# A graph attention kernel: queries and the nodes' rows of the mask in one 768-byte record per partition

**Profile.** The page is one execution under the profiler, slowest core; times in us unless marked ns, Lnnn a source line. Parts: engine busy times, 40 slices in busy tenths (PEclk is TensorE's granted clock), DMA queues, the critical chain, the costliest instruction groups (busy, mean ns, idle before and its releaser), DMA issues. The chain is left out here.

```text
span 3375.8 us, 85365 instructions
## 1 busy us (share of the span) xinstructions
PE 2598.7 (77%) x20525; PEld 2215.2 (66%) x20525; DVE 1800.3 (53%) x5708; ACT 1434.4 (42%) x4457; POOL 2013.8 (60%) x2395
## 2 busy tenths in 40 slices
PE   5566899967777777777777885787877777777777
PEld 3444799966666666666666664676766766666655
DVE  5455345535555555555555775455555555555556
ACT  1000344424444444444444453444444444444467
POOL 5400111127777777777777466777777777777713
PEclk6555899978988899889898898888889888888889
DMA  6898332234444444444445465444444444444410
GB/s 204 272 267 244 118 86 81 80 99 116 113 114 112 114 113 114 113 114 113 113 115 104 101 152 133 115 114 112 114 114 114 114 114 113 113 115 113 106 22 26
DMA packets 527894, 407.14 MB, mean 121 GB/s; under 512 B 195972, under 2 KB 495412, under 8 KB 527464
## 3 DMA queue, kind: packets, MB, share of 16 engines
q1 hardware_dynamic: 413544, 282.02, 28.8%
q0 software_dynamic: 64768, 124.04, 15.5%
q10 hardware_dynamic: 49536, 0.55, 0.8%
HBM read 333.73 MB, written 72.56 MB: 120 GB/s over the span
## 5 line engine op out<-in xcount | busy, mean ns | idle before, releaser
L1359 POOL DMA_INDIRECT a_ring<-xg,edge x1792 | 1691.2, 944 | 569.2 <-issue 534.1
L1515 DVE SCALAR_TENSOR_TENSOR acc_all<-acc_all,a_decay,bank 128x130 f32 x1792 | 627.0, 350 | 270.3 <-issue 38.6
L1373 PE MATMUL bank<-ident,a_ring 128*128 128x128 f32 x1792 | 301.5, 292 | 551.8 <-DMA a_ring<-xg,edge 551.0
L1497 DVE TENSOR_REDUCE a_bound<-bank 128x4 f32<-128x512 f32 x448 | 309.8, 691 | 645.2 <-PE bank L1391 644.3
L1373 PEld LDWEIGHTS bank<-ident,a_ring 128*128 128x128 f32 x1792 | 201.0, 147 | 645.6 <-DMA a_ring<-xg,edge 644.2
L1410 PE MATMUL bank<-a_ring,a_weight_t 128*128 128x130 f32 x3584 | 593.2, 320 | 5.9 <-DVE acc_all L1515 5.7
L1410 PEld LDWEIGHTS bank<-a_ring,a_weight_t 128*128 128x128 f32 x3584 | 555.8, 235 | 8.1 <-DVE acc_all L1515 7.9
L1453 ACT ACTIVATE a_x_t<-bank,a_run 128x128 f32<-128x128 f32 x896 | 255.4, 368 | 439.7 <-DVE a_run L1500 438.3
L1391 PE MATMUL bank<-a_x_t,a_query 128*128 128x128 f32 x1792 | 299.9, 318 | 0.0
L1464 ACT ACTIVATE a_weight_t<-bank 128x512 f32<-128x512 f32 x448 | 272.5, 608 | 37.1 <-PE bank L1400 35.6
L1391 PEld LDWEIGHTS bank<-a_x_t,a_query 128*128 128x128 f32 x1792 | 250.3, 216 | 24.9 <-issue 3.5
(11 more groups left out here) (276 smaller groups left out, 4260.4 us busy)
## 6 DMA issues: line engine op xcount, KB each, us to landing
a_query<-rec SPq DMA_DIRECT2D x896, 128.0 KB
c_ring<-in_edge_attr SPq DMA_DIRECT2D x344, 192.0 KB, 3.8
a_ring<-xg,edge POOLq DMA_INDIRECT x1792
rec<-u_q_scores SPq DMA_DIRECT2D x98, 256.0 KB
rec<-p_q_scores SPq DMA_DIRECT2D x98, 256.0 KB
a_shared<-nrows SPq DMA_DIRECT2D x896, 8.5 KB
a_shared<-crows SPq DMA_DIRECT2D x224, 28.0 KB
c_node<-drec ACTq DMA_DIRECT2D x344, 1.5 KB
```

The costliest lines, as they stand in the source:

```text
L1359: pool.indirect_dma_start(out=ring[:, k, t, 0:FEAT], out_offset=None, in_=rows_of[:, :], in_offset=bass.IndirectOffsetOnAxis(ap=tiles_of(k ...
L1373: last = pe.transpose(xt_bank(k)[:, t * P:(t + 1) * P], ring[:, k, t, 0:FEAT], ident[:, :])
L1497: dve.tensor_reduce(bound[:, k, :, STEPS - 1:STEPS].rearrange("q t s -> q (t s)"), score_bank(k), AX.X, ALU.max, negate=True).then_inc(max ...
L1515: dve.scalar_tensor_tensor(here, here, decay[:, k, t:t + 1], sum_bank(t), ALU.mult, ALU.add).then_inc(added, 1)
```

**Starting point.**

- median of 3 runs: 3381.0 us (3380.46 to 3382.45)
- the profiled execution: 3377.41 us, span 3375.8 us
- GpSimd gathers, both attentions: from 736.5 to 3210.1 us
- update stage, 560 to 580 us: TensorE busy 20.00 of 20.00 us, DMA share 0.26
- attention, 1000 to 1600 us: GpSimd busy 453.68, TensorE 460.58 of 600 us, DMA share 0.42
- stage between, 1920 to 1960 us: TensorE 34.30, VectorE 32.72, GpSimd 27.80 of 40 us, DMA share 0.65

**Computes.**

```python
def _tconv(x, src, dst, ea, Wq, bq, Wk, bk, Wv, bv, We, Ws, bs):
    q = (x @ Wq + bq).reshape(n, H, C)
    k = (x @ Wk + bk).reshape(n, H, C)
    v = (x @ Wv + bv).reshape(n, H, C)
    e = (ea @ We).reshape(-1, H, C)
    kj = k[src] + e
    alpha = jnp.einsum('ehc,ehc->eh', q[dst], kj) / jnp.sqrt(jnp.float32(C))
    amax = jax.ops.segment_max(alpha, dst, num_segments=n)
    ex = jnp.exp(alpha - amax[dst])
    denom = jax.ops.segment_sum(ex, dst, num_segments=n)
    w = ex / (denom[dst] + 1e-16)
    msg = (v[src] + e) * w[:, :, None]
    out = jax.ops.segment_sum(msg, dst, num_segments=n).reshape(n, D)
    return out + x @ Ws + bs

recv_agg = segment_sum(edge_attr, dst)
h = relu(concat([recv_agg, x, u]) @ W1 + b1);  x = layernorm(x + h @ W2 + b2)
h = relu(_tconv(x, ..., W*1));  h = relu(_tconv(h, ..., W*2))
out = layernorm(x + h)
```

**Change tried.**

`rec` and `nrows` become one DRAM tensor `asked` with 192 f32 words (768 bytes) a window and partition: 128 words of queries, and in the last 64 words, on partitions 0 to 16, the 128 bf16 of the mask's node rows. The attention stage loads `asked` with one DMA a pair of windows (192 KB) in place of one of 128 KB and one of 8.5 KB. The query stages store the scores with two DMAs for each copy: partitions 0 to 16 with 512 bytes a window (their last 256 bytes are written by the stores of the mask's rows), partitions 17 to 127 with all 768 bytes, whose last 256 are zeros that GpSimd writes to the buffers once a stage. The list of windows, which shared a tile with the node rows, lies in two partitions of the smaller tile and is loaded by two DMAs.

```diff
-    rec = [nc.dram_tensor(f"rec{n}", [P, 2 * NWIN, FEAT], F32).ap() for n in (1, 2)]
-    nrows = [nc.dram_tensor(f"nrows{n}", [KROWS, 2 * NWIN, P], BF16).ap() for n in (1, 2)]
+    asked = [nc.dram_tensor(f"asked{n}", [P, 2 * NWIN, FEAT + P // 2], F32).ap() for n in (1, 2)]
+    nrows = [a[0:KROWS, :, FEAT:FEAT + P // 2].bitcast(BF16) for a in asked]
...
-SCORES_LAND, TERMS_LAND = 16 * 2, 16 * HEADS
+SCORES_LAND, TERMS_LAND = 16 * 4, 16 * HEADS
...
-    return {"scores": sb(f"{name}_scores", [FEAT, GW, FEAT]), "terms": sb(f"{name}_terms", [HR, P]),
+    whole = sb(f"{name}_whole", [FEAT, GW, FEAT + P // 2])
+    return {"whole": whole, "scores": whole[:, :, 0:FEAT], "terms": sb(f"{name}_terms", [HR, P]),
...
 def store_scores(sp, m, layer, group, put, stored):
 
-    here = m["rec"][layer][:, bass.ds(group * 2 * GW, 2 * GW), :].rearrange("p (w d) c -> p w d c", d=2)
+    here = m["asked"][layer][:, bass.ds(group * 2 * GW, 2 * GW), :].rearrange("p (w d) c -> p w d c", d=2)
     for d in (0, 1):
-        sp.dma_start(here[:, :, d:d + 1, :].rearrange("p w d c -> p w (d c)"), put["scores"][:, :, :]).then_inc(stored, 16)
+        for rows, wide in ((slice(0, KROWS), FEAT), (slice(KROWS, P), FEAT + P // 2)):
+            sp.dma_start(here[rows, :, d:d + 1, 0:wide].rearrange("p w d c -> p (w d) c"), put["whole"][rows, :, 0:wide]
+                         ).then_inc(stored, 16)
...
+            for k in (0, 1):
+                pool.memset(put[k]["whole"][:, :, FEAT:FEAT + P // 2], 0.0).then_inc(blank, 1)
...
-        query = sb("query", [P, QS, QUAD, FEAT])
-
-        shared = sb("shared", [P // 4 + 1, 2 * QS, QUAD, P], BF16)
-        codes, nodes = shared[0:KROWS, 0:QS, :, :], shared[0:KROWS, QS:2 * QS, :, :]
+
+        query = sb("query", [P, QS, QUAD, FEAT + P // 2])
+        nodes = query[0:KROWS, :, :, FEAT:FEAT + P // 2].bitcast(BF16)
+
+        shared = sb("shared", [P // 2 + 1, QS, QUAD, P], BF16)
+        codes = shared[0:KROWS, :, :, :]
...
-                    sp.dma_start(query[:, q, here, :], rec[:, bass.ds(w, 2), :]).then_inc(query_in[q], 16)
-                    sp.dma_start(nodes[:, q, here, :], nrows[:, bass.ds(w, 2), :]).then_inc(query_in[q], 16)
+                    sp.dma_start(query[:, q, here, :], asked[:, bass.ds(w, 2), :]).then_inc(query_in[q], 16)
...
-            sp.dma_start(listed[:, :, :, :].rearrange("a x r k -> a (x r k)"),
-                         m["tlist"].rearrange("a x r k -> a (x r k)")).then_inc(list_in, 16)
+            for at, here in zip(lists, (slice(0, 2), slice(2, 3))):
+                sp.dma_start(at.rearrange("a x r k -> a (x r k)"),
+                             m["tlist"][:, here, :, :].rearrange("a x r k -> a (x r k)")).then_inc(list_in, 16)
...
-                    last = pe.matmul(score_bank(k)[:, t, :], query[:, k % QS, t, :], x_t[k % XS][:, t * P:(t + 1) * P],
+                    last = pe.matmul(score_bank(k)[:, t, :], query[:, k % QS, t, 0:FEAT], x_t[k % XS][:, t * P:(t + 1) * P],
```

More of the change, by code:

```diff
@@ L246, in listed_row @@
 def listed_row(nc, eng, listed, r, x, end):
-    here = listed[:, x, bass.ds(r, 1), :].rearrange("a r k -> a (r k)")
+    here = listed[x][:, bass.ds(r, 1), :].rearrange("a r k -> a (r k)")
     _, values = nc.values_load_multi_w_load_instructions(
@@ L1026, in update_stage @@
         NORMED = 5
+        blank = c.enter_context(nc.semaphore("u_blank"))
         def hid_out(k, j):
@@ L1051, in step @@
                     store(w - 1, 1 - k)
+            sp.wait_ge(blank, 2)
             rolled(sp, NW, step)
@@ L1248, in attend_stage @@
     bank, ident, edge = m["bank"], m["ident"], m["edge"]
-    rows_of, rec, nrows, crows, trec, acc_all = (
-        m["xg"][layer], m["rec"][layer], m["nrows"][layer], m["crows"], m["trec"], m["acc_all"])
+    rows_of, asked, crows, trec, acc_all = (m["xg"][layer], m["asked"][layer], m["crows"], m["trec"], m["acc_all"])
     QS, PART = NS // 2, 2
@@ L1265, in attend_stage @@
         ring = sb("ring", [P, NS, QUAD, RW])
-        query = sb("query", [P, QS, QUAD, FEAT])
-        shared = sb("shared", [P // 4 + 1, 2 * QS, QUAD, P], BF16)
-        codes, nodes = shared[0:KROWS, 0:QS, :, :], shared[0:KROWS, QS:2 * QS, :, :]
-        listed = shared[P // 4:P // 4 + 1, :, :, :].rearrange("a k t e -> a (k t e)").bitcast(I32)[
-            :, 0:TCAP // RT * 3 * NS].rearrange("a (x r k) -> a x r k", x=3, k=NS)
+        query = sb("query", [P, QS, QUAD, FEAT + P // 2])
+        nodes = query[0:KROWS, :, :, FEAT:FEAT + P // 2].bitcast(BF16)
+        shared = sb("shared", [P // 2 + 1, QS, QUAD, P], BF16)
+        codes = shared[0:KROWS, :, :, :]
+        lists = [shared[a:a + 1, :, :, :].rearrange("a k t e -> a (k t e)").bitcast(I32)[
+            :, 0:n * TCAP // RT * NS].rearrange("a (x r k) -> a x r k", x=n, k=NS) for a, n in ((P // 4, 2), (P // 2, 1))]
+        listed = [at[:, x, :, :] for at, x in ((lists[0], 0), (lists[0], 1), (lists[1], 0))]
         TURN, SCORE, XS = 4, 3, 4
@@ L1333, in step @@
                 if k % QS == 0:
-                    sp.wait_ge(list_in, 16)
+                    sp.wait_ge(list_in, 32)
                     at.queries = listed_row(nc, sp, listed, at.r * 2 + k // QS, 0, 2 * NWIN - 2)
@@ L1378, in mask_scores @@
                 k = body % NS
-                pe.wait_ge(query_in[k % QS], at.value(2 * 64, 64 * (1 + body // QS)))
+                pe.wait_ge(query_in[k % QS], at.value(2 * 32, 32 * (1 + body // QS)))
                 pe.wait_ge(codes_in[k // PART], at.turns(16, body))
@@ L1533, in _ @@
             dve.wait_ge(ready, 5)
-            dve.wait_ge(list_in, 16)
+            dve.wait_ge(list_in, 32)
             begin = Round(dve, dve.snap(last_tiles(dve, m) * 0))
@@ L1640, in project_stage @@
         put = [query_buffers(sb, f"q{k}") for k in (0, 1)]
+        blank = c.enter_context(nc.semaphore("p_blank"))
         stored = [c.enter_context(nc.semaphore(f"p_stored{k}")) for k in (0, 1)]
```

**Forecast.** GpSimd's gathers were taken to bound the attentions, TensorE the update stage, and store landings to be part of the loop in the stage between. Terms: 0 + 9 = +9 us, predicted 3390 us, range 3379 to 3405.

**Outcome.** New time over old: 1.2351, so slower.

The changed kernel takes 4174.85 us (median; 4172.73 to 4176.49) against 3379.92 us for the kernel before (eight runs of each): a ratio of 1.2351, 95% interval 1.2338 to 1.2365, or 795 us more. The profiled execution has a span of 4171.9 us.

A forecast was written before the change was run, and what follows sets the result against it.

The forecast's parts named there:

- The step that failed: Between the attentions: 227 KB more a group over 16 engines at 17 bytes/ns, 0.8 us; DMA share 0.64 to about 0.85.
- Its parts, 7 to 12 us and 1 us: Query stages: later landings over 49 groups, 7 to 12 us; zeros, split list and longer drain, about 1 us.
- the 9 us: Whole kernel: the predicted net loss, 0 for both attention layers plus 9 us for the query stages.
- The update stage: First query stage: TensorE busy 20.00 of 20.00 us, DMA share 0.26, so the added stores cost 0 us.
- The stage between: Second query stage: landings 0.3 to 0.5 us later, half of that a group, 49 groups: 7 to 12 us lost.
- The attentions: Both attention layers: GpSimd gathers set the pace, about 1.25 us each; fewer, wider SyncE loads change 0 us.
- The way to the other side: Landings hardly longer at share 0.85, pace kept, attention starts and tails 1 to 3 us shorter: 3379 us; faster 0.08.

**Why the prediction was wrong.**

**The main cause.** The forecast was 3390 us; the kernel took 4174.85. The loss is in how the score stores were cut. To leave the mask's rows alone on partitions 0 to 16, each store of 128 partitions became one of 17 and one of 111 partitions, and such stores keep only few of the 16 DMA engines at work: the DMA share was 0.21 and 0.22 in the two stages that store queries. The kernel before, with nothing changed but this cut at partition 17 (same bytes, same layout), took 3946.02 us; with the cut at partition 16 it took 3380.05 us, as the kernel before does. The changed kernel with the same bytes stored in pieces of 32, 96 and 15 partitions (called the mended stores from here on) took 3398.2 us. So the cut is enough for a loss of 566 us in the old layout, and without it 777 of the 795 us are gone in the new one.

**How few engines.** The traces give no engine by number, but their packet records show how many packets are on the way at once. In the changed kernel it was exactly three for 54% of the time from 500 to 1000 us, and hardly ever none. With the cut into 19 and 109 partitions, which took 5286.0 us, it was exactly one for 80% of the time from 600 to 1500 us. With the cut at partition 16 it was ten or more for 64% of the time in the stage between. The single packets were no slower: one of 512 bytes took 27 ns (median) in the update stage of the kernel before and of those with the cuts at 17 and at 19. With the cut at 19, 524 KB took 24.2 to 26.0 us a group, which is 20.2 to 21.6 bytes/ns, about what one engine would carry with such packets back to back (512 bytes in 27 ns are 19 bytes/ns, an estimate).

The Trainium skill, "DMA: Bandwidth & Descriptors", section "Why a DMA increments its semaphore by 16 and not by 1", has a rule by which 17 partitions go to 1 engine and 111 to 3, 19 and 109 to one each, and 16, 112, 32 and 96 to 16. The traces agree: three packets at once, one, and ten or more, as above. By an estimate from that rule, the fullest engine of the changed kernel gets a third of each of two stores of 341 KB, the two stores of 35 KB whole and a sixteenth of the `xg` store, some 301 KB; at 14.4 and 13.2 us a group that is 20.9 and 22.8 bytes/ns. For the kernel before with the cut at 17 the same estimate is 225 KB in 12.5 and 10.4 us, 18.0 and 21.6 bytes/ns. That the same engine carries both stores is read from this fit and not seen, and the fit is looser in the update stage, where SyncE's queue carries the mask rows' stores as well. An uneven cut also makes the second store start at an odd partition. The mended stores have a small one that starts at partition 17, and the loss is gone, which speaks against the start as the cause.

**The step that failed.** The prediction divided the 227 KB added to a group by the rate of 16 engines and got 0.8 us a group and a share of 0.85. (Its parts, 7 to 12 us and 1 us, add up to 8 to 13, not to the 9 us it went on with; beside the loss this is nothing.) The number of bytes was right; that 16 engines would carry them was taken for granted, though the diff changes the outermost dimension of every score store. What had to be priced was the fullest engine, not the mean. The measured share in the stage between went down, from 0.64 to 0.22, while a group went from 3.9 to 13.2 us.

**The update stage.** The prediction put it at 0 us, since TensorE is busy throughout and the DMA share is low. This failed for the same reason. TensorE did set the pace there before (busy 280.00 of 280 us between 420 and 700 us before) with a DMA share of 0.30, which looked like room. A group took 7.5 us; in the changed kernel it took 14.4 us, of which SyncE spent some 13 us issuing stores, so the stage turned from TensorE-bound to DMA-bound, and 344.5 us of the loss arose ahead of the first gather. The engine that waited was VectorE, 270.3 us of 500, for the store of `xg`: not a score store, but one that is issued behind them on the same queue. With the mended stores the stage took 361.7 us for 360.1 between its first and last `xg` store, so 0 was nearly right for the bytes alone.

**The stage between.** The prediction said that it waits for stores to land, and would lose 7 to 12 us to later landings. This was right in part: buffers are filled again only when their stores have landed. But the wait moved. Before, VectorE waited for the small stores of the mask's rows (22.8 us in 180); in the changed kernel ScalarE waits for the score stores, 240.1 us in a window of 300. With the mended stores the stage came out 17.0 us longer (203.6 us for 186.6 between its first and last `xg` store), at a share of 0.80, and there too it was ScalarE that waited, 70.3 us in 150. So the estimate of the share (0.85) was close when its assumption held, and the price put on it was too low. Two more stores alone add nothing here (186.1 us with the cut at 16, for 186.6 before); whether all 17 us are the 227 KB, or some of them the two extra stores of zeros of 15 partitions, was not separated.

**The attentions.** The prediction counted 0 us: GpSimd's gathers set the pace there, so fewer loads save nothing and wider ones cost nothing. This held. From the first gather to the first `xg` store after it, attention 1 takes 1152.3 us before, 1152.2 in the changed kernel and 1152.5 with the mended stores. A gather stays at 944 ns, and the DMA share went from 0.42 to 0.48. So the change had nothing to gain where it was aimed, and its price lies in the stages that write the record.

**The way to the other side.** The prediction's strongest way to a faster kernel, 3379 us, was that the stage between keeps its pace and the attentions start and end faster. It did not come true: the stage did not keep its pace, and neither attention got shorter. From its first to its last gather each of them took about 1117.5 us, before and in the changed kernel.

**What to carry to other kernels.**

Where a diff cuts a DMA by partitions, look at the counts of the pieces, and not only at their bytes: in the stage between, a group whose stores had 17 and 111 partitions took 10.4 us where one with 16 and 112 took 3.9, and moving the cut by one partition was worth 566 us in all. Price a DMA stage by its fullest engine. A low mean DMA share beside waits for landings, with a flat rate, was here the mark of stores that ran on few engines, not of room. And if one load is made out of two, ask first whether the loads set any pace, and what the stores that build the record will cost.

**What the runs showed of the hardware that was not expected.**

- When stores with few engines stand in SyncE's queue, issuing lasts longer, that of other stores too. In the stage between, the issue of an unchanged 64 KB store of 128 partitions took 344 ns (median) before, 3868 ns in the changed kernel, and 9712 ns with the scores cut into 19 and 109 partitions. In the update stage the same store was issued as fast as before (356 ns), and it was the issues of the score stores that grew (393 to 1766 ns, median). SyncE, for which the page gives no busy time, was occupied nearly all the time in the stage between of the changed kernel:

```profile
2468.21 3.61 SPq L1668 DMA_DIRECT2D xg<-p_h  x1
2472.03 8.78 SPq L992 DMA_DIRECT2D asked<-p_q_whole  x4
2481.08 4.12 SPq L1668 DMA_DIRECT2D xg<-p_h  x1
```

  (Start and duration in us.) From 2468.21 to 2481.08 us it issued for 12.39 of 12.87 us. Before, the two score stores of a group were issued in 0.93 us.

- The granted TensorE clock fell with the idle time: in the stage between it was 0.98 from 1920 to 2070 us before, 0.63 from 2400 to 2700 us in the changed kernel, and 0.57 in the run with 19 and 109 partitions. ScalarE waits for landings in 240.1 of the 300 us of the second window and TensorE waits behind it, so the clock is read as following the loss; no run held it apart.
